# First FFN: who splits the expert weights, and when the gates are turned

**Profiler page.** One profiled execution on the slowest core, in us unless ns is written; L12 is line 12 of the kernel. 1 busy time (PEld: TensorE's weight loads), 2 busy tenths in 40 slices (PEclk: granted clock), 3 DMA queues, 4 the chain that ended last, 5 costly groups with the idle time before them and its releaser, 6 DMA issues.

```text
span 1885.5 us, 31139 instructions
## 1 busy us (share of the span) xinstructions
PE 1757.6 (93%) x11860; PEld 1013.8 (54%) x11860; DVE 1323.8 (70%) x2440; ACT 1354.4 (72%) x1807; POOL 49.2 (3%) x37
## 2 busy tenths in 40 slices
PE   4899889999998999989979999999999999997898
PEld 4688633333334788768855444444444444435687
DVE  5877652200003777759979899999999999934798
ACT  5788746898986888755543577877887787885554
POOL 2300000400000000000000000000000000000000
PEclk9999887999998999979985899999999999998999
DMA  4353000311011111142200000001000100100222
GB/s 139 105 209 90 23 12 1 118 62 46 1 46 45 51 52 51 51 144 70 67 12 0 2 2 2 2 2 35 2 2 2 52 2 2 52 2 1 74 62 67
DMA packets 46319, 83.07 MB, mean 44 GB/s; under 512 B 5360, under 2 KB 16752, under 8 KB 46192
## 3 DMA queue, kind: packets, MB, share of 16 engines
q1 hardware_dynamic: 45040, 80.95, 13.3%
q10 hardware_dynamic: 1152, 0.31, 0.1%
HBM read 64.99 MB, written 16.25 MB: 43 GB/s over the span
## 4 chain that ended last, share of the span: by engine, by line
PE 56%; DVE 23%; issue 14%; ACT 5%; DMA 1%; DVEq 1%; SPq 0%; ACTq 0%
PE PS L409 16%; DVE PM L1212 15%; PE PS L422 12%; PE PS L566 7%; PE PS L553 7%; PE PS L647 2%; PE PS L575 2%; PE PS L459 2%; PE PS L557 1%; PE PS L384 1%; DVE HS L1009 1%; ACT SCR L880 1%; PE PS L368 1%; ACT SCR L871 1%; PE PS L486 1%
## 5 line engine op out<-in xcount | busy, mean ns | idle before, releaser
L1212 DVE TENSOR_REDUCE PM<-PS 128x1 f32<-128x512 f32 x1024 | 620.0, 682 | 16.1 <-PE PS L647 10.8
L880 ACT ACTIVATE SCR<-PS 128x1024 f32<-128x1024 f32 x512 | 523.3, 1025 | 139.5 <-PE PS L553 139.1
L553 PE MATMUL PS<-STK,STK 32*128 32x512 f32 (+1 forms) x1664 | 392.7, 484 | 7.2 <-ACT SCR L871 4.2
L647 PE MATMUL PS<-STK,STK 32*128 32x512 f32 x1024 | 383.0, 515 | 9.1 <-DVE PM L1212 3.9
L409 PE MATMUL PS<-XS,WS 128*128 128x512 f32 x1536 | 383.8, 400 | 2.1 <-ACT XN L816 1.3
L575 PE MATMUL PS<-SCR,VA 128*32 128x256 f32 (+1 forms) x4096 | 327.1, 391 | 12.4 <-DVE OS L1164 9.7
L1009 DVE TENSOR_TENSOR HS<-XN,HS 128x512 fp32r<-128x512 f32 x384 | 269.5, 720 | 95.5 <-ACT HS L807 89.5
L409 PEld LDWEIGHTS PS<-XS,WS 128*128 128x128 f32 x1536 | 297.6, 194 | 68.9 <-ACT XN L816 3.3
L553 PEld LDWEIGHTS PS<-STK,STK 32*128 32x128 f32 x1664 | 154.0, 183 | 323.8 <-issue 194.3
L422 PE MATMUL PS<-HS,WS 128*128 128x512 f32 x1152 | 291.2, 397 | 19.7 <-DVE HS L1009 9.9
L807 ACT CAST HS<-XN 128x512 fp32r<-128x512 f32 x384 | 231.3, 622 | 103.6 <-DVE XN L1005 103.5
(11 more groups left out here) (130 smaller groups left out, 901.4 us busy)
## 6 DMA issues: line engine op xcount, KB each, us to landing
GB<-gate_rows SPq DMA_DIRECT2D x128, 256.0 KB, 3.2
WS<-split_experts SPq DMA_DIRECT2D x16, 768.0 KB, 7.6
split_experts<-WS SPq DMA_DIRECT2D x8, 1024.0 KB, 5.9
WS<-split_experts SPq DMA_DIRECT2D x8, 1024.0 KB, 7.5
split_experts<-STAGE SPq DMA_DIRECT2D x8, 768.0 KB, 3.7
W<-in_L_ffn_w SPq DMA_DIRECT2D x16, 256.0 KB, 6.6
W<-in_L_ffn_W SPq DMA_DIRECT2D x8, 256.0 KB, 3.5
W<-in_L_ffn_W SPq DMA_DIRECT2D x8, 128.0 KB, 3.9
```

The costliest lines, as they stand in the source:

```text
L553: ins = pe.matmul(PS[:, bank + i, 0:width], STK[1][rows(j), hg, kb * P:(kb + 1) * P], STK[0][rows(j), hg, q0:q0 + width], start=True, stop ...
L647: pe.matmul(PS[:, 5 + turn % 3, :], STK[0][j, hg, q0:q0 + P], STK[1][j, hg, i * QT:(i + 1) * QT], start=True, stop=True).then_inc(q["mps"], 1)
L880: nc.scalar.activation(prob[:, k % 2, 2 * part:2 * part + 2, :], PS[:, 2 * part:2 * part + 2, :], ACT.Exp, scale=SCALE1).then_inc(q["ex"], 1)
L1212: v.tensor_reduce(PM[:, (k % HG) * BPT + quarter, i:i + 1], PS[:, 5 + turn[1] % 3, :], AX_X, ALU.max).then_inc(q["mused"], 1)
```

**Old kernel.**

- time, median of 3 runs (lowest to highest): 1886.94 us (1886.75 to 1899.91)
- the profiled execution: its own time, its span: 1887.33 us, 1885.5 us
- busy over the span: TensorE, ScalarE, VectorE, GpSimd: 93%, 72%, 70%, 3%
- GELU of 128x512 (L816) and rounding of 128x512 (L807), mean: 693 ns, 622 ns
- second part of 128x512 on VectorE (L1009), mean over the program: 720 ns
- first hidden product of the first unit starts: 33.7 us
- twelve products of a unit in the chain of waits from 75 us on: 2.72 us
- gate rows spread by DMA, from issue to landing, median: 3.2 us

**Computes.**

```python
x = x + 0.5 * _L0_ffn_ref(_layernorm(x), ...)      # "ffn0a": the change is in here
x = x + _L0_attn_ref(_layernorm(x), ...)
x = x + 0.5 * _L0_ffn_ref(_layernorm(x), ...)
x = x + 0.5 * _L1_ffn_ref(_layernorm(x), ...)
x = x + _L1_attn_ref(_layernorm(x), ...)
x = x + 0.5 * _L1_ffn_ref(_layernorm(x), ...)

def _L0_ffn_ref(x, ...):                           # x: 1 x 2048 x 128, 8 experts, 2 per token
    router_logits = x @ router_w.T + router_b + 0.1 * expert_weights
    top_p, top_i = top_k(softmax(router_logits), 2)
    top_p = top_p / top_p.sum(-1)
    h = gelu(x @ w1[e] + b1[e])                    # w1[e]: 128 x 512
    expert_out = h @ w2[e] + b2[e]                 # w2[e]: 512 x 128
    return (top_p * expert_out[chosen two]).sum()
```

**Patch.** The second parts of the weights of experts 1 to 7 are subtracted on VectorE and that of expert 0 on GpSimd. Before, GpSimd did all eight. The first parts of experts 0 to 3 stay on ScalarE, with two of them now behind the square root where there was one; those of experts 4 to 7 stay on GpSimd and no longer wait for the gates. VectorE's subtractions stand between the activations' second parts of the four token groups (experts 1 to 3) and behind units 1 and 2 (experts 4 to 7). The turning of the gates stands before unit 3's hidden products on TensorE, and its copy before unit 3's GELUs on ScalarE. The first two hunks of TensorE and ScalarE lie in functions that all FFNs use (`GATES_AT` is 3).

```diff
--- before.py
+++ after.py
@@ -442,10 +442,10 @@
 
                 hidden(0)
                 for u in range(1, NU + 1):
+                    if u == GATES_AT:
+                        turn_gates()
                     if u < NU:
                         hidden(u)
-                    if u == GATES_AT:
-                        turn_gates()
                     if u > E and u % E == 2:
                         turn_back(u // E - 1)
                     output(u - 1)
@@ -758,12 +758,13 @@
             def ln(L):
                 q = s[L]
                 if L == "ffn0a":
-                    for e in range(BY_SCALAR - 1):
-                        first_weights(e)
+                    first_weights(0)
+                    first_weights(1)
                 act.wait_ge(s_var, STAGE[L])
                 nc.scalar.activation(SD[:, :], VE[:, :], ACT.Sqrt).then_inc(s_sd, 1)
                 if L == "ffn0a":
-                    first_weights(BY_SCALAR - 1)
+                    first_weights(2)
+                    first_weights(3)
                 if L == "ffn0b":
                     for slot in s_unstage:
                         act.wait_ge(slot, E // 2 * DMA)
@@ -808,6 +809,8 @@
 
                 for u in range(NU):
                     e = u % E
+                    if u == GATES_AT:
+                        turned_gates()
                     for c in range(C):
                         if u > 0:
                             act.wait_ge(q["hid" if C == C0 else "raw"], (u - 1) * C + (c + 1))
@@ -821,8 +824,6 @@
                             first_part(u, c - 1)
                         if u == 1 and c == 1:
                             exponential()
-                        if u == GATES_AT and c == 1:
-                            turned_gates()
                     first_part(u, C - 1)
 
             def stack(q, hg, w, g, bank, n):
@@ -1061,16 +1062,36 @@
                     x = X[:, g * BPT:(g + 1) * BPT, :].rearrange("p b d -> p (b d)")
                     v.tensor_tensor(x, x, PS[:, 2, :], ALU.add).then_inc(q["bdone"], 1)
 
+                raw0 = experts(W, *SHAPE[0])[0]
+                first, second = (experts(WS[:, i, :], *SHAPE[0])[0] for i in range(2))
+
+                def second_weights(e):
+
+                    if e < BY_SCALAR:
+                        v.wait_ge(s_whi, e + 1)
+                    else:
+                        v.wait_ge(s_wlink, e - BY_SCALAR + 1)
+                    v.wait_ge(q["ws"], e)
+                    v.tensor_tensor(second[:, e, :], raw0[:, e, :], first[:, e, :].bitcast(F32), ALU.subtract).then_inc(q["ws"], 1)
+
+                for g in range(NQ):
+                    second_parts(g)
+                    if L == "ffn0a" and g + 1 < NQ:
+                        second_weights(g + 1)
                 if L == "ffn0a":
                     v.wait_ge(s_early, DMA * NEARLY)
-                for g in range(NQ):
-                    second_parts(g)
                 route_languages()
                 route_first()
                 unit(0)
                 route_second()
                 unit(1, gates=True)
+                if L == "ffn0a":
+                    second_weights(4)
+                    second_weights(5)
                 unit(2)
+                if L == "ffn0a":
+                    second_weights(6)
+                    second_weights(7)
                 unit(3)
                 if L == "ffn0a":
                     v.wait_ge(s_mask, 2)
@@ -1313,19 +1334,15 @@
             raw0, raw1 = experts(W, *SHAPE[0])[0], experts(W, *SHAPE[1])[0]
             first, second = (experts(WS[:, i, :], *SHAPE[0])[0] for i in range(2))
 
-            for e in range(BY_SCALAR):
-                pool.wait_ge(s_whi, e + 1)
-                pool.tensor_tensor(second[:, e, :], raw0[:, e, :], first[:, e, :].bitcast(F32), ALU.subtract).then_inc(s["ffn0a"]["ws"], 1)
+            pool.wait_ge(s_whi, 1)
+            pool.tensor_tensor(second[:, 0, :], raw0[:, 0, :], first[:, 0, :].bitcast(F32), ALU.subtract).then_inc(s["ffn0a"]["ws"], 1)
+            for e in range(BY_SCALAR, E):
+                pool.wait_ge(s_w[e], 2 * DMA)
+                pool.tensor_copy(first[:, e, :], raw0[:, e, :]).then_inc(s_wlink, 1)
             pool.wait_ge(s_early, DMA * NEARLY)
             pool.tensor_copy(EX[:, :, :].rearrange("p i n -> p (i n)"), EXF)
             pool.tensor_scalar(MASK[:, 0, :], IDN[:, :], OUT_OF_SIGHT, None, ALU.mult).then_inc(s_mask, 1)
             pool.tensor_copy(MASK[:, 1, :], LATE).then_inc(s_mask, 1)
-            pool.wait_ge(s_gate, 1)
-            for e in range(BY_SCALAR, E):
-                pool.wait_ge(s_w[e], 2 * DMA)
-                pool.tensor_copy(first[:, e, :], raw0[:, e, :]).then_inc(s_wlink, 1)
-                pool.wait_ge(s_wlink, e - BY_SCALAR + 1)
-                pool.tensor_tensor(second[:, e, :], raw0[:, e, :], first[:, e, :].bitcast(F32), ALU.subtract).then_inc(s["ffn0a"]["ws"], 1)
             pool.wait_ge(s["ffn0a"]["o"], NU)
             ones_column("attn0")
             pool.wait_ge(s["attn0"]["ye"], len(LATER))
```

**Effect.** The edit saved 1.3% of the run time.

| | before | after |
|---|---|---|
| median of 7 runs each | 1897.91 us | 1876.25 us |
| lowest, highest | 1886.75, 1900.96 us | 1861.12, 1877.02 us |
| ratio after to before, 95% interval | | 0.9874 (0.9829 to 0.992) |
| profiled execution: its time, its span | 1887.33, 1885.5 us | 1861.12, 1859.3 us |

The change makes the kernel about 1.3% faster. Executions of one kernel are either short (about 1887 us before, 1861 us after) or 11 to 16 us longer (about 1899 and 1877 us, at a lower mean granted clock: 0.943 to 0.946 against 0.954 after), and both profiled executions are short ones, so the 26.2 us between their spans can be read from the traces.

What follows compares the result with a forecast made beforehand. VectorE was taken to set the end of the first FFN's opening, with TensorE running back to back afterwards. Gains of 4.5 + 3 + 1.5 = 9 us gave a forecast of 1878 us, range 1870 to 1885.

Steps and rivals of the forecast that it cites:

- a sum of 9 us: Whole forecast gain, all in the first FFN's opening: 4.5 us behind the gates, 3 in the layer norm, 1.5 from TensorE's clock.
- That mechanism: First FFN's opening: GpSimd's splits and VectorE's activation second parts get in each other's way.
- Behind the gates: First FFN, VectorE: ten second parts and four weight subtractions take 12.5 us against 18.0, gain 5.5, of which 4.5 kept.
- ScalarE's pace there: First FFN's units: ScalarE needs 5.3 us a unit, so VectorE waits a little and 4.5 of 5.5 us is kept.
- The layer norm: First FFN's start: small steps of 2.02 and 2.27 us fall to near 0.2; 3 of 4 us kept.
- GpSimd's early roundings: First FFN's layer norm: GpSimd's roundings now fall close by, one reason to keep 3 of 4 us.
- TensorE's clock: First FFN's output products: TensorE idles less and keeps its clock, worth 1.5 us more.
- the later stages are untouched: After the first FFN's opening: TensorE runs back to back and later stages do not change, so the gain reaches the end.
- the rows might bind even when turned early: First FFN: spread gate rows come about as soon as the chain, may bind briefly; nothing taken from the sum.
- The rival of the prediction: First FFN: subtractions delay units 2 and 3, roundings disturb the layer norm; 3 us slower, 1890 us; no separate chance given.

**Why the prediction was right in its direction and wrong in where the time came from.**

The forecast was 1878 us from a sum of 9 us, and within 1% as the likeliest outcome. The median came out at 1876.25 us, but the gain is larger than the sum: 26.2 us between the two profiled executions (spans of 1885.5 and 1859.3 us), and a ratio of 0.9874 (0.9829 to 0.992) over the runs, most likely more than 1%, which the forecast gave a chance of 0.03. That the median is near the forecast is luck: the forecast started from 1886.94 us, a median of three runs, and over seven runs the kernel before has 1897.91 us, 21.7 us above the kernel after.

**The main cause, about 12 of 14 us in the first FFN: GpSimd no longer holds VectorE up.** That mechanism was forecast, and behind the gates it is shown from both sides. With the rounding and subtraction of experts 4 to 7 put back on GpSimd, VectorE needed 18.2 us again for ten second parts and the first FFN ended 8.7 us later, though VectorE had less to do. With GpSimd given the same amount of copies and subtractions for nobody, it ended 9.7 us later.

- *Behind the gates: 4.5 us forecast, 7.2 us measured.* From the end of the gates' computation to unit 3's output products it was 18.8 us (49.15 to 67.91 us) and is 11.6 us (44.01 to 55.58 us). The sum took 1.4 us for a weight subtraction, which took 1.2 us, and 0.69 us for an activation's second part, of which one came every 0.63 us in a row of them. It kept 1 us back for waits on ScalarE, which hardly came; ScalarE's pace there, written as 5.3 us a unit, comes to 5.2.
- *The layer norm: 3 us forecast, 5.1 us measured*, at the first addition to the logits (33.88 and 28.73 us). The two slow steps fell from 2.02 and 2.27 us to 0.18 and 0.17 us, and VectorE's way from the square root to the normalisation from 5.4 to 1.3 us. ScalarE's second rounding there and a later start at the logits took back about 0.5 us each, so this part was sized well. What the sum left out is that the square root itself runs 1.9 us earlier (16.31 and 14.43 us), since ScalarE rounds two experts ahead of it and not three. No run changed that order alone. GpSimd's early roundings did disturb, but behind the point that counts: the eight normalisations took 3.58 us instead of 2.21, and the first of VectorE's subtractions 2.06 us instead of the 1.22 us that it took where GpSimd stood still.
- *TensorE's clock: 1.5 us forecast, 1.6 us measured.* After a wait of 3.3 us the first dozen products took 4.43 us and the next 2.96; after a wait of 1.1 us they took 3.03 and 2.72. The granted clock before the change was 0.62 between 58 and 62 us, behind a wait of 1.8 us, and 0.50, the lower level of 1.2 GHz, between 70 and 72 us, behind the wait of 3.3 us; after the change it was 1.00, the upper level of 2.4 GHz, throughout 54 to 70 us. The Trainium skill, "TensorE: Matmul & The Clock Gate", section "Part 1: The HAM clock gate (the "warmup" mystery)", says that an idle TensorE falls to 1.2 GHz and a busy one returns to 2.4 GHz; the trace agrees, with these clocks. How much such a fall costs varies: in the kernel before with only the gates turned early the same 24 products took 8.5 us and not 7.4, with the gating in the same place.

**The step that failed: "the later stages are untouched".** The turning of the gates stands in the code that all four FFNs run. In the three later ones it was worth 10.4 us (1.5, 3.9 and 4.9 us), and the prediction gave it nothing; nor was the change's worth to be read from the first 70 us alone. In the third FFN before the change VectorE stood 4.0 us for the first spread gate row; the rows' way from the copy is 1.5 us to memory and 3.6 us back. Turned ahead of unit 3's hidden products, the gates leave TensorE 3.3 us after they are ready and not 6.4, and the wait is gone. In the fourth FFN the same wait fell from 4.0 to 0.7 us, in the second VectorE's idle time ahead of the first gating from 2.1 to 0.2 us. The kernel before with only the gates moved has a profiled span of 1875.4 us against 1885.5 us, with exactly these FFNs shorter, and the kernel after with the gates moved in the first FFN alone one of 1872.6 us against 1859.3 us.

**In the first FFN the earlier gates were worth little**, as the sum had it: with them put back everywhere in the kernel after the first FFN was only 0.6 us longer, VectorE idling 0.58 us for the rows. In the kernel before, whose queue on VectorE is the longer one, they gained nothing there. The forecast's thought that the rows might bind even when turned early did not come true: the first spread was issued at 49.2 us and the gating came at 54.8 us straight behind VectorE's own work.

**The rival of the prediction**, that subtractions in VectorE's queue make TensorE and ScalarE wait until 1890 us, did not happen. A wait on VectorE for the first gating is still there, 1.1 us against 3.3.

The Trainium skill, "SBUF — State Buffer", section "Who interferes with whom", says that VectorE and GpSimd share a pair of ports, and that a VectorE instruction with two inputs in SBUF contends with a GpSimd instruction that reads SBUF. The trace agrees: with experts 1 to 3 back on GpSimd, VectorE steps that need 0.17 to 0.18 us alone took 1.98 and 2.27 us beside GpSimd's 2.3 us subtractions, and 0.94 to 0.95 us beside its 1.0 us roundings. The holding up goes both ways: GpSimd's subtractions, 2.3 us in the opening, took 2.7 us beside VectorE's second parts.

What stays open is the 1 us or so in each attention stage. The second attention took 753.5 to 754.1 us in the three kernels whose gates are turned late in the FFNs ahead of it and 752.7 to 753.2 us in the five others; nothing was looked up about why. The first has no such order, 372.3 to 373.6 us in seven of the eight. In the eighth, with experts 1 to 3 back on GpSimd, the profiled execution took 1881.8 us and its first attention 386.3 us, with the granted clock at 0.82 from 300 to 375 us where the kernel after has 1.00 from 293 to 368 us; no experiment was made on it.

**What to carry to other kernels.**

When GpSimd runs beside VectorE, price its instructions by what they take from VectorE: a VectorE step of 0.2 us can cost as long as the GpSimd instruction beside it, so GpSimd work belongs into stretches where VectorE idles or before them. When a diff moves a line in a helper, list every stage that calls the helper and read the waits of each: here a shared line gave 10 us where nobody had looked. And cut the span at fixed marks in both traces before explaining a difference; the stage that the diff is named for held just over half of it, 14.0 of 24.4 us in the four FFNs.

**What the runs showed of the hardware that was not expected.**

A subtraction of 128x1024 float32 takes 1.21 to 1.23 us on VectorE alone, less than twice the 0.69 us of a 128x512 one, and 2.35 us on GpSimd with nothing but VectorE's short statistics steps beside it. Ten VectorE instructions interleaved with eight of GpSimd took 18.2 us in all three kernels that had them, 1.8 us each and not 0.6 to 0.7 us. The same wait of TensorE, 3.0 to 3.3 us, was followed by 24 products in 7.4 us in one kernel and in 8.5 us in another, as the granted clock fell for a shorter or a longer stretch.
